# Two linked low-rank layers on one core: where the weight splits stand, and how the last tile's activations are turned

### Which function is being tuned?

```python
# x: (128, 32, 512), 4096 tokens of width 512
# layer 0: a dense product, plus 8 low-rank experts (rank 16) under a top-2 gate
base   = einsum('btd,od->bto', x, W)
logits = einsum('btd,ed->bte', x, Wr) + bias              # 5.0 on the row's own expert
gates  = softmax over the top 2 of logits, 0 elsewhere
h      = einsum('btd,erd->bter', x, A)
x = x + base + 2.0 * einsum('bter,bte,eor->bto', h, gates, B)
# layer 1: a gated MLP, F = 1376, one of 16 adapters (rank 16) for each row of the batch
gate = x @ W_gate.T + 0.5 * (x @ A_gate[idx].T) @ B_gate[idx].T
up   = x @ W_up.T   + 0.5 * (x @ A_up[idx].T)   @ B_up[idx].T
act  = silu(gate) * up
x = x + act @ W_down.T + 0.5 * (act @ A_down[idx].T) @ B_down[idx].T
```

### What does the change do?

Layer 0's chunks take other numbers of pieces ahead of their gates (`BEFORE`) and behind them (`BEHIND`), and there are four staging tiles in place of three; three small tiles move in memory. Steps 4 and 5 of the split of the down weights move from the end of slot 0 into slot 1, and two waits for the store of layer 0's last chunk go, one moves to the first write of `y`. The last tile (31) is stored, turned and split in its three blocks of columns, into places of its own: the memory of the gate and up weights for its high and low part, of `s_sb[0]` for its residual, of `b_sb` for its low-rank factor. Its down product runs in slot 32 bank by bank (`h`), and slot 33 keeps its low-rank product and the sum; SyncE's queue stores its result.

```diff
-NSTAGE = 3
-PER_CHUNK = 4
+NSTAGE = 4
+
+BEFORE, BEHIND = (0, 2, 2, 2, 2, 2, 2, 0), (2, 2, 2, 2, 2, 2, 1, 0)
...
+        last_hi, last_lo = (wg_hi[:, k, 0:NF * P].rearrange("p (f c) -> p f c", f=NF) for k in range(2))
+        last_res = s_sb[0][:]
+        last_bd = b_sb[:, 0:D]
+        FT = [(FO[fb] // P, FO[fb] // P + -(-FN[fb] // P)) for fb in range(NB)]
...
+        def pieces_before(c):
+            first = sum(BEFORE[:c]) + sum(BEHIND[:c])
+            return range(first, first + BEFORE[c])
+
+        def pieces_behind(c):
+            first = pieces_before(c).stop
+            return range(first, first + BEHIND[c])
...
@@ sync
-            sp.wait_ge(x1_stored, 16 * NCH)
             for q in range(2):
                 sp.dma_start(wd_stage[q][:], wdn[:, 2 * q:2 * q + 2]).then_inc(wd_landed[q], 16)
...
+                elif at == NT:
+                    sp.wait_ge(up_summed, NB * NT)
+                    gather_bd(before, last_bd, last_bd_landed)
...
             slots(sp, slot)
+            sp.wait_ge(last_added, 2)
+            sp.dma_start(out[(NT - 1) * P:], last_res).then_inc(last_stored, 16)
+            sp.wait_ge(last_stored, 16)
@@ gpsimd
+                if at == NT:
+                    pool.wait_ge(y_turned, NB * NT - 1)
+                    load_residual(NT - 1, last_res.rearrange("p (g c) -> p g c", g=BPT), last_landed)
@@ scalar
             for c in range(NCH):
-                for n in pieces_of(c)[:2]:
+                for n in pieces_before(c):
                     split_hi(n)
...
-                for n in pieces_of(c)[2:]:
+                for n in pieces_behind(c):
                     split_hi(n)
...
+            def store_last(fb):
+                f0, f1 = FT[fb]
+                act.wait_ge(y_turned, NB * (NT - 1) + fb + 1)
+                act.dma_start(act_dram.rearrange("p (q c) -> p q c", q=4)[:, :, SEQ * f0:SEQ * f1],
+                              y[:, :, f0:f1].rearrange("p q f b -> p q (f b)")).then_inc(y_last_stored[fb], 16)
+
+            def turn_last(fb):
+                f0, f1 = FT[fb]
+                act.wait_ge(y_last_stored[fb], 16)
+                turned = act_dram.rearrange("(g a) (q c) -> q a g c", g=BPT, q=4)[:, :, :, SEQ * f0:SEQ * f1]
+                for q in range(4):
+                    act.dma_start(z[SEQ * q:SEQ * q + SEQ, :, f0:f1].rearrange("a g f b -> a g (f b)"),
+                                  turned[q]).then_inc(z_last_landed[fb], 16)
+
+            def split_last(fb):
+                f0, f1 = FT[fb]
+                act.wait_ge(z_last_landed[fb], 64)
+                nc.scalar.copy(last_hi[:, f0:f1].rearrange("p f (g b) -> p g f b", g=BPT), z[:, :, f0:f1]).then_inc(last_hi_done, 1)
+
             def split_act(i):
...
                 nc.scalar.copy(z_hi[:].rearrange("p f (g b) -> p g f b", g=BPT), z[:]).then_inc(z_hi_done, 1)
+                place_adn(i)
+
+            def place_adn(i):
+                after(act, down_summed, i)
                 act.wait_ge(adn_landed, 64 * i + 64)
                 nc.scalar.copy(wd[:, :, D:].rearrange("p f (b r) -> p b f r", b=BPT),
                                adn_sb[:].rearrange("p b (f r) -> p b f r", r=R1)).then_inc(adn_copied, 1)
...
@@ scalar, slot
-                    act.wait_ge(x1_stored, 16 * NCH)
                     split_wd_hi(0)
                     split_wd_hi(1)
-                if at >= 1 and has(at, -1):
+                if at == 1:
+                    split_wd_hi(4)
+                    split_wd_hi(5)
+                    act.wait_ge(wd_lo_done, 6)
+                if at >= 1 and has(at, 0):
                     split_act(i - 1)
...
+                    if at == NT - 1:
+                        store_last(0)
                     silu(i, s, 2)
-                    if at == 0:
-                        split_wd_hi(4)
-                        split_wd_hi(5)
+                if at == NT:
+                    act.wait_ge(z_lo_done, NT - 1)
+                    turn_last(0)
+                    store_last(1)
+                    turn_last(1)
+                    store_last(2)
+                    act.wait_ge(up_summed, NB * NT)
+                    split_last(0)
+                    turn_last(2)
+                    split_last(1)
+                    split_last(2)
+                    place_adn(NT - 1)
@@ vector (the chunks' loop as on ScalarE), slot
+                if at == NT:
+                    for fb in range(NB):
+                        split_last(fb)
                 if at >= 2:
-                    turn_td(i - 2, banks)
+                    turn_td(i - 2, last_ps if at == NT + 1 else down_ps)
...
+                if at == 1:
+                    split_wd_lo(4)
+                    split_wd_lo(5)
+                if 2 <= at <= NT:
+                    add_out(i - 2, down_ps, res[:].rearrange("p g c -> p (g c)"), res_landed, 64 * (i - 2) + 64, out_added)
+                elif at == NT + 1:
+                    add_out(NT - 1, last_ps, last_res, last_landed, 64, last_added)
...
-                    hidden(i, s, 2)
-                    if at == 0:
-                        split_wd_lo(4)
-                        split_wd_lo(5)
+                    hidden(i, s, 2, at)
@@ tensor
+            def last_down(f0, f1, h):
+
+                for f in range(f0, f1):
+                    for fb in range(NB):
+                        if f == FT[fb][0]:
+                            pe.wait_ge(last_lo_done, fb + 1)
+                    for part, w in ((last_hi, 2 * f), (last_hi, 2 * f + 1), (last_lo, 2 * f)):
+                        mm = nc.tensor.matmul(last_ps[h], part[:, f], wd[:, w, h * DH:(h + 1) * DH],
+                                              start=(f == 0 and part is last_hi and w == 0), stop=False, skip_group_check=True)
+                return mm
...
+                if at == NT:
+                    last_down(0, FT[0][1], 0)
+                    pe.wait_ge(adn_copied, NT)
+                    last_down(0, FT[1][1], 1)
+                    low_rank_out(NT - 2, down_ps, bd_sb, bd_landed, 64 * (NT - 1))
+                    last_down(FT[2][0], FT[2][1], 1).then_inc(down_summed, 1)
+                    last_down(FT[0][1], NF, 0)
+                if at == NT + 1:
+                    low_rank_out(NT - 1, last_ps, last_bd, last_bd_landed, 64)
```

More of the change, by code:

```diff
@@ L87, in build @@
         wg_hi, wg_lo = pair("wg", [P, KD, 2 * F])
-        st = sb("st", [P, 2, 2, P], F32R)
-        sd = sb("sd", [P, 2, P], F32R)
         t_diag = sb("t_diag", [P, 2, P])
@@ L92, in build @@
         own = sb("own", [P, BPT])
-        t_own = sb("t_own", [P, BPT, 4 * R1])
         t_sum = sb("t_sum", [P, 2, R1])
@@ L110, in build @@
         yx = sb("yx", [P, D])
+        t_own = sb("t_own", [P, BPT, 4 * R1])
+        sd = sb("sd", [P, 2, P], F32R)
+        st = sb("st", [P, 2, 2, P], F32R)
         only0 = ExitStack()
@@ L196, in build @@
         out_summed, out_added = sem("out_summed"), sem("out_added")
+        y_last_stored = [sem(f"y_last_stored{fb}") for fb in range(NB)]
+        z_last_landed = [sem(f"z_last_landed{fb}") for fb in range(NB)]
+        last_hi_done, last_lo_done, last_landed = sem("last_hi_done"), sem("last_lo_done"), sem("last_landed")
+        last_bd_landed, last_added, last_stored = sem("last_bd_landed"), sem("last_added"), sem("last_stored")
         block = ctx.enter_context(nc.Block())
+        def pieces_before(c):
[4 more added lines that the diff above has]
+            return range(first, first + BEHIND[c])
         def pieces_of(c):
-            return range(min(PER_CHUNK * c, NP), min(PER_CHUNK * (c + 1), NP))
+            return range(pieces_before(c).start, pieces_behind(c).stop)
         def slots(eng, slot):
@@ L258, in gather_adn, with gather_bd @@
                                  adn_dram[bass.ds(e, 1)].rearrange("e p c -> (e p) c")).then_inc(adn_landed, 16)
-            def gather_bd(named):
+            def gather_bd(named, to=bd_sb, done=bd_landed):
                 for b, e in enumerate(named):
-                    sp.dma_start(bd_sb[SEQ * b:SEQ * b + SEQ].bitcast(F32), bd_dram[bass.ds(e * (2 * R1), 2 * R1)]).then_inc(bd_landed, 16)
+                    sp.dma_start(to[SEQ * b:SEQ * b + SEQ].bitcast(F32), bd_dram[bass.ds(e * (2 * R1), 2 * R1)]).then_inc(done, 16)
             for k in range(KD):
@@ L317, in slot @@
                     gather_b(named, 0)
-                if at >= 2 and has(at, -1):
+                if at >= 2 and has(at, 0):
                     sp.wait_ge(out_summed, i - 1)
                     gather_bd(before)
+                elif at == NT:
+                    sp.wait_ge(up_summed, NB * NT)
+                    gather_bd(before, last_bd, last_bd_landed)
                 if has(at, 1):
@@ L380, in load_tile, with load_residual @@
                 pool.dma_start(xt_in[:], x1_v[:, :, bass.ds(i * P, P)]).then_inc(xt_landed, 16)
-            def load_residual(i):
+            def load_residual(i, to=res[:], done=res_landed):
```

(65 more changed lines are left out.)

### Where does the old version spend its time?

The page is one execution under the profiler, slowest core; times in us unless marked ns, Lnnn a source line. Parts: engine busy times, 40 slices in busy tenths (PEclk is TensorE's granted clock), DMA queues, the critical chain, the costliest instruction groups (busy, mean ns, idle before and its releaser), DMA issues.

```text
span 1094.8 us, 18764 instructions
## 1 busy us (share of the span) xinstructions
PE 1053.8 (96%) x5888; PEld 951.1 (87%) x5888; DVE 497.3 (45%) x1128; ACT 222.8 (20%) x296; POOL 146.5 (13%) x265
## 2 busy tenths in 40 slices
PE   7999999699999999999999999999999999999994
PEld 5777787599999999999999999999999999999984
DVE  5676664544444444444444444444444444444331
ACT  4343321311111111111211111111111111111110
POOL 2010000101111111111111111111111111111111
PEclk9999999899999999999999999999999999999997
DMA  8778647766666666666666666666666666666541
GB/s 279 244 259 325 225 165 228 237 196 199 199 196 199 194 194 191 196 197 194 197 195 195 196 195 196 199 190 189 197 198 195 191 196 194 197 190 195 187 115 39
DMA packets 115359, 217.86 MB, mean 199 GB/s; under 512 B 19841, under 2 KB 73090, under 8 KB 114946
## 3 DMA queue, kind: packets, MB, share of 16 engines
q1 hardware_dynamic: 77682, 126.31, 39.0%
q10 hardware_dynamic: 23040, 46.15, 14.1%
q0 software_dynamic: 14608, 45.04, 12.8%
HBM read 157.52 MB, written 59.90 MB: 199 GB/s over the span
## 4 chain that ended last, share of the span: by engine, by line
PE 90%; DMA 5%; DVE 2%; ACT 1%; issue 1%; SPq 0%; POOL 0%; DVEq 0%; ACTq 0%
PE acc L849 25%; PE rot L759 8%; PE rot L760 7%; PE rot L761 7%; PE acc L759 6%; PE acc L760 6%; PE acc L761 6%; PE aux L759 4%; PE aux L761 3%; PE aux L760 3%; PE rot L824 3%; DMA stage<-wgu 2%; PE rot L839 2%; PE rot L840 2%; PE aux L839 1%
## 5 line engine op out<-in xcount | busy, mean ns | idle before, releaser
L849 PE MATMUL acc<-wd,z_hi 128*128 128x288 f32 x1386 | 244.3, 297 | 2.5 <-DVE z_lo L540 2.5
L849 PEld LDWEIGHTS acc<-wd,z_hi 128*128 128x128 f32 x1386 | 205.5, 189 | 2.7 <-issue 2.6
L849 PE MATMUL acc<-wd,z_lo 128*128 128x288 f32 x693 | 149.6, 296 | 0.0
L759 PE MATMUL rot<-wg_hi,xs_hi 128*128 128x384 f32 (+2 forms) x384 | 142.6, 371 | 1.4 <-ACT s_sb L483 1.4
L760 PE MATMUL rot<-wg_lo,xs_hi 128*128 128x384 f32 (+2 forms) x384 | 141.9, 370 | 0.0
L761 PE MATMUL rot<-wg_hi,xs_lo 128*128 128x384 f32 (+2 forms) x384 | 141.8, 369 | 0.0
L849 PEld LDWEIGHTS acc<-wd,z_lo 128*128 128x128 f32 x693 | 112.6, 189 | 0.0
L696 DVE TENSOR_TENSOR s_sb<-s_sb,acc 128x512 f32<-128x512 f32 (+2 forms) x48 | 30.3, 631 | 171.6 <-PE acc L840 171.6
L696 DVE TENSOR_TENSOR s_sb<-s_sb,rot 128x384 f32<-128x384 f32 (+2 forms) x48 | 30.3, 632 | 168.1 <-PE rot L840 167.5
L386 POOL DMA_DIRECT2D res<-xt_scratch x128 | 70.6, 553 | 91.3 <-DMA out<-res 86.4
L376 POOL DMA_DIRECT2D xt_scratch<-yx x32 | 18.0, 561 | 482.7 <-DVE yx L587 482.7
(11 more groups left out here) (150 smaller groups left out, 1720.9 us busy)
## 6 DMA issues: line engine op xcount, KB each, us to landing
adn_sb<-adn_scratch SPq DMA_DIRECT2D x128, 176.0 KB, 3.8
act_scratch<-y ACTq DMA_DIRECT2D x32, 704.0 KB, 3.9
z<-act_scratch ACTq DMA_DIRECT2D x128, 176.0 KB, 4.3
a_sb<-a_scratch SPq DMA_DIRECT2D x128, 128.0 KB, 4.6
b_sb<-b_scratch SPq DMA_DIRECT2D x128, 128.0 KB, 3.0
b_sb<-b_scratch SPq DMA_DIRECT2D x128, 120.0 KB, 2.4
b_sb<-b_scratch SPq DMA_DIRECT2D x128, 96.0 KB, 2.2
x_scratch<-y_out SPq DMA_DIRECT2D x8, 1024.0 KB, 5.2
```

The source lines that it names most:

```text
L759: nc.tensor.matmul(out, wh, xh, start=first, stop=False, skip_group_check=True)
L849: mm = nc.tensor.matmul(banks[h], part[:, f], wd[:, w, h * DH:(h + 1) * DH], start=(f == 0 and part is z_hi and w == 0), stop=False, skip_ ...
```

### How long did it take before?

| | |
|---|---|
| median of three runs | 1098.86 us |
| profiled execution | 1096.37 us, span 1094.8 us, granted clock 0.985 |
| TensorE (PE) busy | 1053.8 us, 96% of the span |
| VectorE (DVE), ScalarE (ACT), GpSimd (POOL) busy | 497.3, 222.8, 146.5 us |
| granted TensorE clock, 14 to 34 us | 0.92 of full speed |
| granted TensorE clock, 112 to 133 us | 0.92 |
| granted TensorE clock, 196 to 226 us | 0.83 |
| granted TensorE clock, 226 to 281 us | 1.00 |
| granted TensorE clock, 1070 to 1080 us | 0.74 |

### Faster or slower?

Run time went down by 1.8%.

The changed kernel takes 1076.30 us (median of 4 runs, 1075.73 to 1076.66); the kernel before, measured beside it, 1097.78 us (1096.29 to 1099.15). That is 21.5 us less by the two medians. The ratio of runs taken side by side is 0.982, with a 95% interval of 0.9805 to 0.9834, which makes it 18 to 21 us. The profiled execution took 1075.73 us, its span is 1074.1 us, its granted clock 0.993.

A forecast was written before the change was run, and what follows sets the result against it. TensorE was taken as busy without a break in the long middle, so gains come only from its waits elsewhere. Terms of 8.5, 3.5 and 8 us sum to 20 us off 1098.9 us: 1079 us, between 1073 and 1086.

The forecast's parts named there:

- Layer 0: Layer 0's chunks: TensorE's 6.8 us of waits for gates and gated product go, with some 2 us of low clock; 8.5 us.
- 2 us of low clock: Layer 0: some 2 us of TensorE's low clock following the waits was expected to go with them.
- First slots: TensorE's 8.9 us wait for tile 1's low-rank factor: moving two down-weight splits into slot 1 saves 3.5 us.
- only the part behind it goes: Slot 1's wait: the split whose load ends at 198.1 us stays ahead; the part behind goes, 3.5 us, leaving some 5 us.
- The end: Tile 30's down products to the last store's issue: 29.1 us, of which 20.2 us are needed; gain 8 us.
- may cost 1 us: Last tile: the adapter's columns, copied behind the last block's split, may cost 1 us.
- the forecast's 20.2 us: Needed at the end: two downs of 8.8 us, 1.8 us from last low-rank product to store, another low-rank product of 0.7 us.
- The way in which it could have come out slower: Last tile: small blocks slow through DRAM hold TensorE over 20 us at the low clock; about 1101 us, chance of slower 0.03.

### Why the total was right, and two of its three terms were not

The forecast was 1079 us, 20 us less, and 21.5 us were measured. The main cause stands: TensorE no longer waits in layer 0, and the last tile's activations (`act`) have been turned by the time that it is wanted. With layer 0 alone put back the kernel took 1085.5 us in place of 1076.3 us; with the last tile alone put back, 1085.0 us. But two terms were mis-sized, in opposite directions.

**Layer 0: forecast 8.5 us, measured 9.2 us.** This step held, with its mechanism. The 6.8 us of waiting for the gates and the gated product went. (The waits for the gated product stood in chunks 0, 3 and 4, counted from 0, and not in 0, 4 and 5.) Which half did what: with the new places and only three staging tiles, chunk 0 had no wait, and 2.9 us were left in later chunks; layer 0 then took 3.5 us longer than in the changed kernel. The size is less sure than the mechanism. From chunk 0's first dense product to the end of layer 0 the traces of the kernel before and of the changed kernel differ by 11.1 us, so that 4.3 us went beside the waits, where the forecast had 2 us of low clock. The changed kernel's traced execution had by chance begun those products 2.0 us later, which brings 11.1 down to 9.2 us. With layer 0's old places and three staging tiles the same stretch took only 8.2 us longer than in the changed kernel, with 7.0 us of waiting and a granted clock of 1.00 behind it. That execution took 1082.0 us, and others of the same kernel up to 1088.0 us, at lower mean granted clocks: the low clock seems to come in some executions only.

**First slots: forecast 3.5 us, the wait shrank by 0.9 us.** The step that failed was "only the part behind it goes": it took VectorE's low-rank factor for the only thing that TensorE waited for. The wait had a second holder close behind: the rows of the B factor, whose gather stands on SyncE's queue behind four loads of down weights that wait for splits. It started at 190.8 us and landed at 197.1 us, while the factor was ready at 194.4 us. VectorE's side came as forecast, as the factor alone would have left a wait of 5.1 us. With that gather moved ahead of two of the loads, TensorE waited for VectorE again, for 6.2 us, and went on 2.1 us earlier; the kernel took 1073.7 us. Tile 0's stretch up to the end of this wait gained 1.7 us in all; the other 0.8 us came from a wait for ScalarE in slot 0, 1.4 us before and 0.6 us now, which the forecast did not have and which is 0.5 to 1.2 us in the other traces.

**The end: forecast 8 us, measured 10.2 us.** Up to the last store's issue, which is all that the forecast counted, the gain was 5.65 us, 2.4 us short. Most of the step held: TensorE no longer waits for the turned blocks (2.5 us before) or for VectorE's reduction (4.3 us before). The step that failed there is "may cost 1 us": the wait for the adapter's columns was 2.55 us, since the copy stands behind the last block's split on ScalarE, and the clock fell behind it, so that 21 products took 4.59 us. With the copy ahead of that split the wait was 1.05 us, the products took 3.07 us at a granted clock of 1.00, and the kernel took 1072.8 us. The stretch from tile 30's down product to the last store's issue was then 21.1 us, which is the forecast's 20.2 us (20.1 us by its own rows) and 1 us for the copy. The two levels of the clock are 1.2 and 2.4 GHz. In the changed kernel's stretch from 196 to 200 us, behind the wait in slot 1, the granted clock is 0.50, the lower of them:

```profile
196.00:200.00 4.00, 2.77 (x9) 2.81 (x10) 0.95 (x2) 1.60 (x3) 0.00 (x0) 0.50 1.00 234
```

The Trainium skill's page "TensorE: Matmul & The Clock Gate", section "Part 1: The HAM clock gate", has the same two levels, with the low one as what the engine falls back to when idle. This row agrees, and so does the 0.73 of the stretch with the 2.55 us wait, in which both levels are mixed.

The other 4.6 us of the end were in no step: the last store's move from GpSimd's queue to SyncE's was not priced at all. The time from the last store's issue to the end fell from 9.13 to 4.55 us. With the store left on SyncE's queue and only a wait for it added to GpSimd's program, it was 8.85 us again. So the end comes long after GpSimd's last wait: 6.83 to 6.86 us after the last store's landing in the three traces in which GpSimd waits for it. In the five in which it does not, the end comes 6.78 us after the landing of tile 30's store, GpSimd's own last one, and most of that time now lies under the last products. The last store's own landing is a small part: by the list of transfers the stores to the output took 2.6 us on GpSimd's queue and the last one 2.0 us on SyncE's, 0.6 us apart, which is far from 4.6 us. The Trainium skill's page "DMA: Bandwidth & Descriptors", section "Specifications", gives a first byte after about 1 us on GpSimd's path and about 0.6 us on SyncE's. These landings agree in direction.

**The way in which it could have come out slower**, the small blocks being slow through DRAM, did not come. The stores of the last two blocks landed in 2.81 and 2.67 us, the loads of the last one in 1.9 to 2.0 us, where the whole tile's store has a median of 3.9 us and each of its loads 4.6 us.

So the total lay within its range because 2.6 us too much in one place and 2.4 us in another were covered by 4.6 us that nobody had counted. That cover was luck. The 0.7 us more of layer 0, the 0.8 us of slot 0 and 0.4 us given back in the long middle make up the 20.7 us between the two traces.

### What carries over to other kernels?

When a wait is to be shortened, ask of every operand of the waiting instruction when it is ready, not only of the one that the profile names: a queue that works in order can hold the next one back at nearly the same time. At the end of a kernel, count the time from the last store to the end as a row of its own, and let an engine that closes slowly have its last wait well before the last store. A wait of 2.5 us cost TensorE more than half as much again behind it here, by the clock; an operation moved ahead of another on a side engine was enough to avoid it here.

### What did the runs show of the hardware that was not expected?

- The end of the span follows the last store's issue by 8.9 to 9.2 us if GpSimd waits for that store, by 4.5 to 4.6 us if only SyncE does, in three traces of the one kind and five of the other. Both fit one rule of these eight traces: the end comes 6.78 to 6.86 us after the landing of the store that GpSimd waits for last. By it the changed kernel still ends by GpSimd, behind tile 30's store; no run moved that store, so this is not tested. What GpSimd does in that time no record shows.
- The clock fell behind waits of 2.05 to 2.73 us in some places and executions and not in others: behind 2.3 us in layer 0 it stayed at 1.00 in one trace, behind 2.55 us in slot 32 it fell. Behind waits of 1.05 to 1.7 us it stayed at 1.00 wherever this was looked at.
- Chunk 0's first products start at a slower pace for a length that differs from one execution to the next: in the changed kernel's trace they start 0.43 us apart until 14.9 us, in the trace of the run with the added wait on GpSimd, with the same instructions up to there, 0.23 us apart from 9.7 us on. The row of the granted clock from 10 to 15 us reads 1.00 in both, so the cause stays open. Chunk 0's first dense product came at 15.63 us in the one and at 13.02 us in the other, and tile 0's first low-rank product at 169.70 us and at 167.24 us.
